# Y's first products and x times D at scan steps 0 and 1, direction 0's delta products in two parts, the context in two transfers

## Chip, cores and metric

One Trainium2 chip, the same program on its 8 cores, each with its own batch element and nothing exchanged between them. The metric is the device time of the slowest core in microseconds (us). The engines are named as the profile names them: PE is TensorE (PEld its weight loads), DVE is VectorE, ACT is ScalarE, POOL is GpSimd, SP is SyncE, which issues all transfers.

## What is computed

Two decoder layers on x of 8 x 256 x 256, with a context of 8 x 256 x 192: a bidirectional Mamba block, cross attention, a ternary linear layer, latent attention, a second cross attention and a low-rank feed-forward. The change lies in the Mamba block and in the loading of what the first cross attention reads. The reference, cut to that:

```python
def _mamba_inner(xz, conv_w, conv_b, x_proj_w, dt_w, dt_b, A_log, Dp):
    x, z = jnp.split(xz, 2, axis=1)
    x = jax.nn.silu(_causal_conv(x, conv_w, conv_b))
    x_dbl = jnp.einsum('bdl,ed->bel', x, x_proj_w)
    ...
    delta = jax.nn.softplus(jnp.einsum('brl,dr->bdl', dtr, dt_w) + dt_b[None, :, None])
    A = -jnp.exp(A_log)
    dA = jnp.exp(jnp.einsum('bdl,dn->lbdn', delta, A))
    dBu = jnp.einsum('bdl,bnl,bdl->lbdn', delta, Bm, x)
    ...
    def step(h, inp):
        dA_l, dBu_l, C_l = inp
        h = dA_l * h + dBu_l
        return (h, jnp.einsum('bdn,bn->bd', h, C_l))
    ...
    y = jnp.transpose(ys, (1, 2, 0)) + x * Dp[None, :, None]
    return y * jax.nn.silu(z)
```

The inner width is 512, the state has 16 entries, there are two directions.

## The kernel before

Every core holds everything in SBUF. The Mamba scan is done one state entry at a time, so there are 32 scan steps (`STEPS`): 16 for direction 0, 16 for direction 1. In one step a tile is 128 partitions x 1024 (4 channel blocks x 256 positions). Four engines work on it as a pipeline, each with an instruction order written out by hand, tied by semaphores:

- ACT makes the decay exp(delta * A) of a step (L670, four instructions), and for some steps the injection B * delta * x (L601).
- POOL makes the injection of the other steps (`inject_turned`, L452), multiplies the state by C for 24 of the 32 steps (`read_out`, L464), and in steps 3 and 5 makes delta times x of direction 1 (`soft_times_x`, L434). Behind the latter come the context's variance and its root (L481, L483).
- PE turns the injection of step s + 1 into PSUM while step s runs (`inject_step`, L1011, eight transposes), and adds the read-out of step s - 3 into the accumulator Y in PSUM (`sum_step`, L1030, eight transposes, `LAG` = 3).
- DVE runs the scan itself (L1514), and the read-out of the other 8 steps (L1539).

Side work is hung on the steps. `D_STEPS` = (2, 3, 5, 7) says behind which steps PE adds x times D, one channel block each (`x_times_d`, L1061, four products that the trace shows as eight instructions). Y is set to zero just before, at step 2, by two products (`y_begins`, L1056). Step 1 begins with 12 idle products (`keep_warm`, L851). DVE takes the context's statistics at step 3 (L1553) after a wait for `context_in`, their means and variances at step 4 (L1557), and right behind, also at step 4, scales two columns of the context's weights into `g_sc` (L1558, 128 x 2 elements, SBUF to SBUF). At step 7 it makes `c_shift` (L1561), for which ACT waits at step 9.

Ahead of the scan PE runs the x projection of direction 0, the delta products of direction 0 (L898, in `dt_products`, two halves of two products), the x projection of direction 1 (L893), a transpose of B (L907), and the delta products of direction 1. Softplus, du = delta * x, its transposes (L1005) and their copies to SBUF (DVE, L1492) follow; from these copies POOL makes the first injection (`inject_first`, L439). PE turns it in two halves, and the scan starts.

SP has one queue. After the C rows of direction 0 it issues the whole context group (lcols, the context, and seven weight matrices, 2517 KB), then the layers group, the rows and the mask (L388 to L391), then the C rows of direction 1.

Of the kernel before, what the change touches and what calls it, by code (L numbers as in the profile page):

```python
# [23 lines left out]
T = SEQ // P  # L24
# [26 lines left out]

SILU_ORDER = ((0, 1, 2, 3), (0, 2, 3, 1))
LAG = 3
D_STEPS = (2, 3, 5, 7)


DC = 192
# [13 lines left out]
for _name, _n in (("ln2_g", 2), ("ln2_b", 2), ("lnx_g", 2), ("lnx_b", 2), ("ln1_g", 2), ("ln1_b", 2), ("lnl_g", 2),  # L71
# [3 lines left out]
NLCOLS = sum(n for _, n in COLS.values())  # L75
# [8 lines left out]
IN_X, XP = 2 * DIN, CH * XD  # L84
CONTEXT = (("lcols", (P, NLCOLS)), ("ctx", (P, T, DC)), ("wk0", (P, 2, E0)), ("wv0", (P, 2, E0)), ("wq0", (P, 2, E0)),
           ("wq0t", (P, 2, DM)), ("wo0", (P, 2, DM)), ("wkv1", (P, 2, 2 * DM)), ("out_w", (P, CH, DM)))
LAYERS = (("wf", (P, 2, DM)), ("w_dq", (P, 2, LAT)), ("w_kv", (P, 2, LAT + ROPE)),
          ("uq_t", (DK, NH, LAT + 1)), ("uk_t", (DK, NH, LAT + 1)), ("uv_t", (DK, NH, LAT)), ("w_o", (DK, NH, DM)),
          ("fold_q", (P, NH, P)), ("wq1", (P, 2, DM)), ("wlkv1", (P, 2, 2 * DM)), ("wo1", (P, 2, DM)),
# [62 lines left out]
def chunks(ap):  # L152
# [1 line left out]
    return ap.rearrange("p (c l) -> p c l", c=CH)  # L154


SEMAPHORES = """x_in head_in in_x_in in_z_in proj_in_0 proj_in_1 context_in layers_in rows_in mask_in
    c_rows_0 c_rows_1 c_rows_2 c_stored out_stored b1_split b1_turned b1_saved
    consts pads diag_ready a_exped a_ready
    m_moments m_var m_rstd m_normed m_turned norm_t_saved  # L160
# [14 lines left out]
def decoder_kernel(nc, dram):  # L175
    with ExitStack() as stack:
# [188 lines left out]
        @block.sync  # L365
        def _(sp):
            sp.dma_start(x_sb[:, :, :], dram["x"].rearrange("p (t d) -> p t d", t=T)).then_inc(s["x_in"], 16)
            sp.dma_start(region["head"][:, :], dram["head"]).then_inc(s["head_in"], 16)
            sp.dma_start(region["inproj"][:, 0:IN_X], dram["inproj"][:, 0:IN_X]).then_inc(s["in_x_in"], 16)

            sp.wait_ge(s["in_x_in"], 16)
            sp.dma_start(region["inproj"][:, IN_X:2 * IN_X], dram["inproj"][:, IN_X:2 * IN_X]).then_inc(s["in_z_in"], 16)
            for d in range(2):
                for lo, n in ((d * XP, XP), (2 * XP + d * DIN, DIN)):
                    sp.dma_start(region["proj"][:, lo:lo + n], dram["proj"][:, lo:lo + n]).then_inc(s[f"proj_in_{d}"], 16)
            for d in range(2):

                sp.wait_ge(s["xdbl_saved"], d + 1)
                sp.dma_start(c_dram[d], xdbl[RANK + NSTATE:RANK + NSTATE + NPOOL, d, :]).then_inc(s["c_stored"], 16)
                sp.wait_ge(s["c_stored"], 16 * (d + 1))  # L380
                for g, (lo, hi) in enumerate(C_GROUPS):
                    src = c_dram[d:d + 1, lo:hi, :].partition_broadcast(P).rearrange("p a n l -> p (a n) l")
                    if d:

                        sp.wait_ge(s["read_pool"], hi)
                    sp.dma_start(c_rows[:, lo:hi, :], src).then_inc(c_in[g], 16)
                if d == 0:
                    sp.dma_start(region["context"][:, :], dram["context"]).then_inc(s["context_in"], 16)  # L388
                    sp.dma_start(region["layers"][:, :], dram["layers"]).then_inc(s["layers_in"], 16)
                    sp.dma_start(rows[:, :], dram["rows"].partition_broadcast(P).rearrange("p a n -> p (a n)")).then_inc(s["rows_in"], 16)  # L390
                    sp.dma_start(mask_u8[:, :], dram["mask"]).then_inc(s["mask_in"], 16)  # L391
            for t in range(T):
                sp.wait_ge(s["x_added"], 5 * T + t + 1)
                sp.dma_start(dram["out"].rearrange("p (t d) -> p t d", t=T)[:, t, :], x_sb[:, t, :]).then_inc(s["out_stored"], 16)
            sp.wait_ge(s["out_stored"], 16 * T)
# [432 lines left out]
        def _(pe):  # L828
# [19 lines left out]
            def keep_warm(n, bank):  # L848

                for _ in range(n):  # L850
                    pe.matmul(bank[:, 0:SEQ], spin[:, 0:P], spin, start=True, stop=True, skip_group_check=True)  # L851
# [37 lines left out]
            def x_proj(d, lo=0, hi=CH):  # L889
                for i in range(lo, hi):  # L890
                    c = SILU_ORDER[d][i]
                    pe.wait_ge(s["xc_ready"], d * CH + i + 1)
                    last = pe.matmul(BK[6][0:XD, 0:SEQ], xp_w[:, d, c, :], xc[d][:, c, :], start=i == 0, stop=i == CH - 1)  # L893
                if hi == CH:
                    last.then_inc(s["xproj_mm"], 1)
# [12 lines left out]
                                        ident[RANK:RANK + 2 * NSTATE, RANK:RANK + 2 * NSTATE])  # L908
                last.then_inc(s["bt_mm"], 1)

            def dt_products(d):
                for h in range(2):
                    for c in range(2 * h, 2 * h + 2):
                        last = dt_proj(DT[d][:, c * SEQ:(c + 1) * SEQ], d, c)
                    last.then_inc(s["dt_mm"], 1)
# [8 lines left out]
            z_product(1, 1)  # L924
            pe.wait_ge(s["xdbl_saved"], 1)
            pe.wait_ge(s["conv_sum"], 2 * (CH - 1))
            dt_products(0)
            pe.wait_ge(s["proj_in_1"], 32)
            x_proj(1)
            b_turned(0)  # L930
            pe.wait_ge(s["xdbl_saved"], 2)
            dt_products(1)
# [2 lines left out]
            def spare_begins(name):  # L935
                k = job(name)

                if k:
                    pe.wait_ge(s["spare_saved"], k)
                if name == "qb":  # L940
                    pe.wait_ge(s["context_in"], 16)
                elif name == "c_turn":
                    pe.wait_ge(s["c_normed"], T)
                elif name in ("du_0", "du_1"):
                    pe.wait_ge(s["du_ready"], 2 + ("du_0", "du_1").index(name) + 1)
                elif name == "ternary":
                    pe.wait_ge(s["abs_done"], 1)
# [96 lines left out]
            for h in range(2):  # L1044
                pe.wait_ge(s["du_ready"], h + 1)
                du_turn(0, h, half(D[0], h)).then_inc(s["du_turned"], 1)
            b_turned(1)
            for h in range(2):
                pe.wait_ge(s["inject_pool"], h + 1)
                pe.wait_ge(s["du_t_saved"], 2)  # L1050
                injected(0, 2 * h, 2 * h + 2)

            def y_begins():
                for t in range(T):

                    pe.matmul(half(Y, t), spin[:, 0::2], spin.unsqueeze(1).broadcast_to([P, 2, SEQ]), start=True, stop=False, skip_group_check=True)  # L1056

            def x_times_d(c):
                for t in range(T):
                    for d in range(2):  # L1060
                        pe.matmul(half(Y, t)[:, c * P:(c + 1) * P], xc[d][:, c, t * P:(t + 1) * P], d_diag[:, d, c, :], start=False, stop=False, skip_group_check=True)  # L1061

            for step in range(STEPS):
                if step == 1:
                    keep_warm(12, CB)
                if step + 1 < STEPS:
                    inject_step(step + 1)
                if by_vector(step):
                    c_row(step)
                if step == 2:  # L1070
                    y_begins()
                    pe.wait_ge(s["diag_ready"], 2)
                if step >= LAG:
                    sum_step(step - LAG)
                if step in D_STEPS:
                    x_times_d(D_STEPS.index(step))
                if step in FILLED:
                    spare_with(step)
# [830 lines left out]
```

## Time and profile before

| what | us |
|---|---|
| median of 3 runs | 208.07 |
| lowest and highest of them | 207.16, 209.03 |
| the profiled execution, its own time | 206.52 |
| its span on the slowest core (core 2) | 204.7 |
| spans of the 8 cores | 202.2 to 204.7 |
| PE busy in the span of core 2 | 186.4 (91%) |
| DVE busy | 149.6 (73%) |
| ACT busy | 132.2 (65%) |
| POOL busy | 115.3 (56%) |

A span runs from a core's first instruction to its last; the execution's own time is 1.8 us above the longest span. Idle time of an engine is shown with what ended it. Overlapping ends of neighbouring instructions come from the way in which ends are recorded.

### The profile page before, as it was taken

How to read it: one execution, taken by the hardware profiler on the slowest of the kernel's cores; microseconds unless marked ns; L12 is line 12 of the kernel's file. 1: busy time of each engine (PE TensorE's matmuls, PEld its weight loads, DVE VectorE, ACT ScalarE, POOL GpSimd, SP SyncE). 2: the span in 40 equal slices, each digit the busy share in tenths (PEclk: the TensorE clock that was granted, in tenths of full speed). 3: DMA queues.
4: the chain of work that ended last, by engine and by line, in shares of the span. 5: the costliest groups of instructions: out<-in, count | busy, mean ns of one | idle time of the engine just before them, and what ended most of it. 6: DMA issues, size and time to landing. Idle time of an engine off the chain costs nothing.

```text
span 204.7 us, 3513 instructions; the slowest of 8 cores (202.2 to 204.7 us)
## 1 busy us (share of the span) xinstructions
PE 186.4 (91%) x1289; PEld 144.8 (71%) x1289; DVE 149.6 (73%) x231; ACT 132.2 (65%) x323; POOL 115.3 (56%) x130
## 2 busy tenths in 40 slices
PE   7889869948999999999999999999879999989994
PEld 5646657946999788788988786676555578466573
DVE  3294569999689999999999648963796445585522
ACT  3556799990599999999988023354487234584171
POOL 1596099999299999999999841400233020062020
PEclk9999999995799999999999999999999999999999
DMA  5470999997120004000000000000000000000001
GB/s 146 113 208 12 216 274 342 332 337 230 52 102 3 0 0 157 2 0 3 0 0 3 0 0 0 0 5 0 0 0 3 2 0 0 3 0 0 3 0 51
DMA packets 2802, 13.30 MB, mean 65 GB/s; under 512 B 330, under 2 KB 994, under 8 KB 2530
## 3 DMA queue, kind: packets, MB, share of 16 engines
q1 hardware_dynamic: 2786, 13.09, 21.3%
q8 instruction: 10, 0.16, 0.3%
q14 instruction: 6, 0.05, 0.1%
HBM read 12.80 MB, written 0.29 MB: 64 GB/s over the span
## 4 chain that ended last, share of the span: by engine, by line
PE 59%; DVE 10%; ACT 5%; issue 1%; DVEq 0%; ACTq 0%
PE ps L1030 12%; PE ps L1011 12%; PE ps L1245 3%; PE ps L999 2%; PE ps L971 2%; PE ps L1320 2%; ACT delta_region L722 2%; PE ps L1367 2%; PE ps L1103 2%; DVE state L1514 2%; DVE stats_sb L1599 2%; PE ps L1258 1%; DVE x_sb L1615 1%; DVE negm L1690 1%; ACT b_region L722 1%
## 5 line engine op out<-in xcount | busy, mean ns | idle before, releaser
L464 POOL TENSOR_TENSOR ro_region<-state,b_region 128x1024 f32<-128x1024 f32 x20 | 47.3, 2375 | 0.3 <-PE ps L1030 0.3
L1011 PE MATMUL ps<-head_sb,inject 128*128 128x128 f32 x256 | 35.3, 282 | 6.7 <-DVE state L1514 4.6
L670 ACT ACTIVATE soft_region<-delta_region,a_neg 128x255 f32<-128x255 f32 x96 | 40.2, 507 | 0.0
L1011 PEld LDWEIGHTS ps<-head_sb,inject 128*128 128x128 f32 x256 | 29.8, 146 | 10.6 <-ACT inject L601 4.2
L1514 DVE TENSOR_TENSOR_SCAN state<-soft_region,ps 128x1024 f32<-128x1024 f32 x16 | 35.8, 2272 | 0.8 <-PE ps L1011 0.7
L1030 PE MATMUL ps<-head_sb,ro_region 128*128 128x128 f32 x256 | 34.2, 279 | 0.0
L1030 PEld LDWEIGHTS ps<-head_sb,ro_region 128*128 128x128 f32 x256 | 29.2, 144 | 3.0 <-issue 2.0
L506 POOL TENSOR_TENSOR x_sb<-x_sb,rows 128x512 f32<-128x512 f32 x4 | 5.2, 1295 | 33.4 <-DVE ro_region L1592 19.2
L452 POOL TENSOR_SCALAR inject<-inproj_sb,bt 128x512 f32<-128x512 f32 x34 | 23.2, 701 | 0.1
L1514 DVE TENSOR_TENSOR_SCAN state<-b_region,ps 128x1024 f32<-128x1024 f32 (+1 forms) x9 | 18.2, 2037 | 2.0 <-PE ps L1011 1.2
L601 ACT ACTIVATE inject<-inproj_sb,bt 128x512 f32<-128x512 f32 x28 | 18.7, 721 | 0.0
L1514 DVE TENSOR_TENSOR_SCAN soft_region<-soft_region,ps 128x1024 f32<-128x1024 f32 x8 | 18.2, 2270 | 0.6 <-ACT soft_region L670 0.3
L851 PE MATMUL ps<-ones 128*128 128x256 bf16 x92 | 14.0, 308 | 1.0 <-POOL eps_c L402 1.0
L670 ACT ACTIVATE b_region<-delta_region,a_neg 128x255 f32<-128x255 f32 x32 | 13.6, 507 | 0.0
L689 ACT ACTIVATE var_sb<-moments_sb,eps_c 128x1 f32<-128x1 f32 x10 | 2.9, 294 | 16.5 <-DVE moments_sb L1601 16.5
L851 PEld LDWEIGHTS ps<-ones 128*128 128x128 bf16 x92 | 9.9, 111 | 4.6 <-POOL eps_c L402 1.0
L464 POOL TENSOR_TENSOR ro_region<-soft_region,b_region 128x1024 f32<-128x1024 f32 x4 | 9.6, 2389 | 4.8 <-PE ps L1030 4.8
L542 POOL TENSOR_SCALAR delta_region<-delta_region,rinv_sb 128x512 f32<-128x512 f32 x4 | 2.7, 695 | 13.7 <-DVE rinv_sb L1718 13.7
L722 ACT ACTIVATE delta_region<-ps,negm 128x256 f32<-128x256 f32 x16 | 7.4, 481 | 3.5 <-DVE negm L1704 3.4
L1477 DVE SCALAR_TENSOR_TENSOR xc_region<-ps,head_sb,xc_region 128x256 f32<-128x256 f32 x18 | 7.2, 475 | 2.8 <-ACT xc_region L558 2.8
L1245 PE MATMUL ps<-head_sb,delta_region 128*128 128x128 f32 x48 | 7.4, 284 | 1.8 <-DVE delta_region L1738 0.9
L1245 PEld LDWEIGHTS ps<-head_sb,delta_region 128*128 128x128 f32 x48 | 5.1, 141 | 4.5 <-DVE delta_region L1738 1.8
(285 smaller groups left out, 355.7 us busy)
## 6 DMA issues: line engine op xcount, KB each, us to landing
layers_sb<-layers_dram SPq DMA_DIRECT2D x1, 4072.0 KB, 29.5
context_sb<-context_dram SPq DMA_DIRECT2D x1, 2517.0 KB, 17.0
b_region<-c_scratch SPq DMA_DIRECT2D x2, 768.0 KB, 6.8
inproj_sb<-inproj_dram SPq DMA_DIRECT2D x2, 512.0 KB, 5.4
b_region<-c_scratch SPq DMA_DIRECT2D x2, 512.0 KB, 4.6
proj_sb<-proj_dram SPq DMA_DIRECT2D x2, 256.0 KB, 6.1
b_region<-c_scratch SPq DMA_DIRECT2D x2, 256.0 KB, 4.6
rows<-rows_dram SPq DMA_DIRECT2D x1, 512.0 KB, 29.6
```

What stands on the lines that cost most here:

```text
L452: last = pool.tensor_scalar(inject[:, step % INJ, :].rearrange("p (t e) -> p t e", t=T)[:, t, :], du_t[d][:, t, :], bt[:, d, t, n:n + 1], ...
L464: pool.tensor_tensor(chunks(readout[:, step % RO, :]), chunks(state[step % HBUF]), c_rows[:, n:n + 1, :].broadcast_to([P, CH, SEQ]), ALU.m ...
L506: pool.tensor_tensor(x_sb[:, :, :], x_sb[:, :, :], row(name).unsqueeze(1).broadcast_to([P, T, DM]), ALU.add).then_inc(s["x_biased"], 1)
L601: return act.activation(dst, src, ACT.Copy, scale=scale)
L670: last = act.activation(chunks(decay[step % DBUF])[:, c, lo:hi], chunks(delta[d])[:, c, lo:hi], ACT.Exp, scale=a_neg[:, d, at:at + 1])
L722: act.activation(pexp_of(quad)[:, r * keys:(r + 1) * keys], sp[:, r * keys:(r + 1) * keys], ACT.Exp, scale=scale, bias=negm_of(quad)[:, r: ...
L851: pe.matmul(bank[:, 0:SEQ], spin[:, 0:P], spin, start=True, stop=True, skip_group_check=True)
L1011: last = pe.transpose(INJECT[step % 2][:, c * SEQ + t * P:c * SEQ + (t + 1) * P], inject[:, step % INJ, t * DIN + c * P:t * DIN + (c + 1) ...
L1030: last = pe.matmul(half(Y, t)[:, c * P:(c + 1) * P], chunks(readout[:, step % RO, :])[:, c, t * P:(t + 1) * P], ident[:, :], start=False, ...
L1245: last = pe.transpose(turned_in(quad)[:, at:at + P], pexp_of(quad)[:, r * keys + kc * P:r * keys + (kc + 1) * P], ident[:, :])
L1477: dve.scalar_tensor_tensor(out=xc[d][:, c, :], in0=xpad[c][:, at:at + SEQ], scalar=tap, in1=xc[d][:, c, :], op0=ALU.mult, op1=ALU.add).the ...
L1514: dve.tensor_tensor_scan(state[step % HBUF][:, lo:hi][:, way], decay[step % DBUF][:, lo:hi][:, way], INJECT[step % 2][:, lo:hi][:, way], 0 ...
```

## The change

Four edits:

1. `D_STEPS` becomes (0, 1, 3, 5), and `y_begins` moves ahead of step 0. After the transpose of B of direction 1, PE runs 5 idle products, waits for the copies of du (`du_t_saved`), begins Y, and then, for each half, turns the first injection and adds half of channel block 0 of x times D. Block 1 is added at the head of step 1, blocks 2 and 3 behind steps 3 and 5.
2. The idle products at step 1 go from 12 to 6.
3. The second half of direction 0's delta products is moved behind direction 1's x projection.
4. The context group is issued as two transfers: first lcols and the context (426 of its columns), with the semaphore `context_in`, then all the weights, with a new semaphore `context_w_in` that PE waits for at the job "qb" (step 9).

```diff
-D_STEPS = (2, 3, 5, 7)
+D_STEPS = (0, 1, 3, 5)
...
+IN_C = NLCOLS + T * DC
...
-                    sp.dma_start(region["context"][:, :], dram["context"]).then_inc(s["context_in"], 16)
+                    sp.dma_start(region["context"][:, 0:IN_C], dram["context"][:, 0:IN_C]).then_inc(s["context_in"], 16)
+                    sp.dma_start(region["context"][:, IN_C:], dram["context"][:, IN_C:]).then_inc(s["context_w_in"], 16)
...
-            def dt_products(d):
-                for h in range(2):
+            def dt_products(d, halves=(0, 1)):
+                for h in halves:
...
-            dt_products(0)
+            dt_products(0, (0,))
             pe.wait_ge(s["proj_in_1"], 32)
             x_proj(1)
+            dt_products(0, (1,))
             b_turned(0)
...
                 if name == "qb":
                     pe.wait_ge(s["context_in"], 16)
+                    pe.wait_ge(s["context_w_in"], 16)
...
             b_turned(1)
+            keep_warm(5, CB)
+            pe.wait_ge(s["du_t_saved"], 2)
+            y_begins()
+            pe.wait_ge(s["diag_ready"], 2)
             for h in range(2):
                 pe.wait_ge(s["inject_pool"], h + 1)
-                pe.wait_ge(s["du_t_saved"], 2)
                 injected(0, 2 * h, 2 * h + 2)
+                x_times_d(0, (h,))
...
                 if step == 1:
-                    keep_warm(12, CB)
+                    x_times_d(1)
+                    keep_warm(6, CB)
                 if step + 1 < STEPS:
                     inject_step(step + 1)
                 if by_vector(step):
                     c_row(step)
-                if step == 2:
-                    y_begins()
-                    pe.wait_ge(s["diag_ready"], 2)
                 if step >= LAG:
                     sum_step(step - LAG)
-                if step in D_STEPS:
+                if step >= 2 and step in D_STEPS:
                     x_times_d(D_STEPS.index(step))
```

What this does to the order on PE is seen at three places. First, PE ahead of the scan, from the last z product (on `inproj_sb`) over the delta products and x projections (on `proj_sb`) to the transposes of du. Before:

```order
L885 MATMUL ps<-inproj_sb,norm_t 128x512
L898 MATMUL ps<-xdbl,proj_sb 128x256 x4
L893 MATMUL ps<-xc_region,proj_sb 96x256 x4
L907 MATMUL ps<-head_sb,xdbl 128x32 x2
L898 MATMUL ps<-xdbl,proj_sb 128x256 x4
L1005 MATMUL ps<-head_sb,delta_region 128x128 x8
```

With the change:

```order
L888 MATMUL ps<-inproj_sb,norm_t 128x512
L901 MATMUL ps<-xdbl,proj_sb 128x256 x2
L896 MATMUL ps<-xc_region,proj_sb 96x256 x4
L901 MATMUL ps<-xdbl,proj_sb 128x256 x2
L910 MATMUL ps<-head_sb,xdbl 128x32 x2
L901 MATMUL ps<-xdbl,proj_sb 128x256 x4
```

Two delta products stand behind the x projection that was behind them.

Second, PE from the transpose of B of direction 1 (`xdbl`) to step 2; `inject` is the injection, `ones` the idle products (256 columns) and Y's start (512 columns), `d_diag` x times D. Before:

```order
L907 MATMUL ps<-head_sb,xdbl 128x32 x2
L1011 MATMUL ps<-head_sb,inject 128x128 x16
L851 MATMUL ps<-ones 128x256 x12
L1011 MATMUL ps<-head_sb,inject 128x128 x16
L999 MATMUL ps<-xdbl,head_sb 128x256
L1056 MATMUL ps<-ones 128x512 x2
L1061 MATMUL ps<-d_diag,xc_region 128x128 x4
```

With the change:

```order
L910 MATMUL ps<-head_sb,xdbl 128x32 x2
L854 MATMUL ps<-ones 128x256 x5
L1055 MATMUL ps<-ones 128x512 x2
L1016 MATMUL ps<-head_sb,inject 128x128 x4
L1060 MATMUL ps<-d_diag,xc_region 128x128 x2
L1016 MATMUL ps<-head_sb,inject 128x128 x4
L1060 MATMUL ps<-d_diag,xc_region 128x128 x2
L1016 MATMUL ps<-head_sb,inject 128x128 x8
L1060 MATMUL ps<-d_diag,xc_region 128x128 x4
L854 MATMUL ps<-ones 128x256 x6
L1016 MATMUL ps<-head_sb,inject 128x128 x16
L1004 MATMUL ps<-xdbl,head_sb 128x256
```

Ahead of step 2's injection there stand a whole block of x times D and 6 idle products where there were 12 idle products; behind step 2's C row nothing is left.

Third, PE at steps 6 to 8: the turn of direction 1's du (`delta_region`), then the injection, the sum of read-outs (`ro_region`) and x times D. Before:

```order
L1005 MATMUL ps<-head_sb,delta_region 128x128 x4
L1011 MATMUL ps<-head_sb,inject 128x128 x8
L1030 MATMUL ps<-head_sb,ro_region 128x128 x8
L1061 MATMUL ps<-d_diag,xc_region 128x128 x4
L1011 MATMUL ps<-head_sb,inject 128x128 x8
```

With the change:

```order
L1010 MATMUL ps<-head_sb,delta_region 128x128 x4
L1016 MATMUL ps<-head_sb,inject 128x128 x8
L1035 MATMUL ps<-head_sb,ro_region 128x128 x8
L1016 MATMUL ps<-head_sb,inject 128x128 x8
L1035 MATMUL ps<-head_sb,ro_region 128x128 x8
```

Step 7 has lost its block of x times D, so step 9's injection follows the sum directly.

## Rows read from the trace of the kernel before

**Rows 1.** Cores: span and mean granted clock of each.

```profile
core 2: 204.7 us, clock 0.983
...
core 5: 202.2 us, clock 0.992
...
core 7: 203.8 us, clock 0.992
```

**Rows 2.** Core 4, DVE timeline: start, us, instruction [idle before it <-releaser].

```profile
41.77 0.62 DVE L1553 BATCH_NORM_STATS2 c_stats_sb<-context_sb 128x6 f32<-128x192 f32 x2 [2.45 <-DMA context_sb<-context_dram]
```

**Rows 3.** Core 2, DVE timeline, steps 1 to 10.

```profile
29.95 4.47 DVE L1514 TENSOR_TENSOR_SCAN state<-soft_region,ps 128x1024 f32<-128x1024 f32 x2 [0.36 <-PE ps L1011]
...
38.16 2.27 DVE L1514 TENSOR_TENSOR_SCAN state<-b_region,ps 128x1024 f32<-128x1024 f32 x1
...
40.48 4.06 DVE L1558 TENSOR_SCALAR g_sc<-context_sb 128x2 f32<-128x2 f32 x1
44.45 4.45 DVE L1514 TENSOR_TENSOR_SCAN state<-soft_region,ps 128x1024 f32<-128x1024 f32 x2
...
56.77 4.46 DVE L1514 TENSOR_TENSOR_SCAN state<-soft_region,ps 128x1024 f32<-128x1024 f32 x2 [0.35 <-PE ps L1011]
```

**Rows 4.** Core 2, POOL timeline, first injection and steps 4 and 5.

```profile
25.51 1.85 POOL L439 TENSOR_SCALAR inject<-inproj_sb,bt 128x256 f32<-128x256 f32 x4 [6.61 <-DVE inproj_sb L1492]
...
38.55 2.42 POOL L464 TENSOR_TENSOR ro_region<-soft_region,b_region 128x1024 f32<-128x1024 f32 x1
40.88 2.42 POOL L464 TENSOR_TENSOR ro_region<-state,b_region 128x1024 f32<-128x1024 f32 x1
43.20 1.32 POOL L434 TENSOR_TENSOR delta_region<-delta_region,xc_region 128x512 f32<-128x512 f32 x1
```

**Rows 5.** Core 5, DVE timeline, step 4.

```profile
39.91 2.27 DVE L1514 TENSOR_TENSOR_SCAN state<-b_region,ps 128x1024 f32<-128x1024 f32 x1
...
42.24 0.14 DVE L1558 TENSOR_SCALAR g_sc<-context_sb 128x2 f32<-128x2 f32 x1
```

**Rows 6.** Core 5, POOL timeline, the read-out of step 4, behind that of step 3.

```profile
42.26 2.38 POOL L464 TENSOR_TENSOR ro_region<-state,b_region 128x1024 f32<-128x1024 f32 x1 [0.59 <-DVE state L1514]
```

**Rows 7.** Core 2, PE timeline.

```profile
22.18 1.99 PE L898 MATMUL ps<-xdbl,proj_sb 97*128 97x256 f32 x8 [0.28 <-DVE xdbl L1502]
...
29.68 1.47 PE L851 MATMUL ps<-ones 128*128 128x256 bf16 x12
30.99 1.04 PE L1011 MATMUL ps<-head_sb,inject 128*128 128x128 f32 x8
...
34.01 0.60 PE L1056 MATMUL ps<-ones 128*128 128x512 bf16 x2
34.45 1.05 PE L1061 MATMUL ps<-d_diag,xc_region 128*128 128x128 f32 x8
35.34 1.04 PE L1011 MATMUL ps<-head_sb,inject 128*128 128x128 f32 x8
...
46.88 1.94 PE L1011 MATMUL ps<-head_sb,inject 128*128 128x128 f32 x8 [3.47 <-DVE state L1514]
...
69.43 1.06 PE L1011 MATMUL ps<-head_sb,inject 128*128 128x128 f32 x8 [0.24 <-DVE state L1514]
```

**Rows 8.** Core 4, PE timeline, the same instruction as the last row of rows 7.

```profile
68.62 1.06 PE L1011 MATMUL ps<-head_sb,inject 128*128 128x128 f32 x8 [0.24 <-DVE state L1514]
```

**Rows 9.** Core 4, DVE timeline, steps 5 and 6.

```profile
44.68 4.46 DVE L1514 TENSOR_TENSOR_SCAN state<-soft_region,ps 128x1024 f32<-128x1024 f32 x2
```

**Rows 10.** Core 7, POOL timeline, start of the first injection (two of its four instructions).

```profile
27.28 0.93 POOL L439 TENSOR_SCALAR inject<-inproj_sb,bt 128x256 f32<-128x256 f32 x2 [7.40 <-DVE inproj_sb L1492]
```

**Rows 11.** Core 2, DMA issues: KB each, us from issue to landing.

```profile
context_sb<-context_dram SPq DMA_DIRECT2D x1, 2517.0 KB, 17.0
```

**Rows 12.** Core 2, what SP's queue waited for: us in total, times, longest.

```profile
SPq L385 <- POOL ro_region L464: 12.7, 1, 12.7
```

**Rows 13.** Core 2, windows: length, busy of PE, PEld, DVE, ACT, POOL, then PEclk, DMA share, GB/s.

```profile
44.00:54.00 10.00, 7.12 (x32) 6.17 (x33) 8.49 (x6) 2.62 (x6) 6.44 (x8) 0.66 0.67 211
```

More of the change, by code:

```diff
@@ L154, in chunks @@
     return ap.rearrange("p (c l) -> p c l", c=CH)
-SEMAPHORES = """x_in head_in in_x_in in_z_in proj_in_0 proj_in_1 context_in layers_in rows_in mask_in
+SEMAPHORES = """x_in head_in in_x_in in_z_in proj_in_0 proj_in_1 context_in context_w_in layers_in rows_in mask_in
     c_rows_0 c_rows_1 c_rows_2 c_stored out_stored b1_split b1_turned b1_saved
@@ L1046, in _ @@
                 du_turn(0, h, half(D[0], h)).then_inc(s["du_turned"], 1)
-            b_turned(1)
-            for h in range(2):
-                pe.wait_ge(s["inject_pool"], h + 1)
-                pe.wait_ge(s["du_t_saved"], 2)
-                injected(0, 2 * h, 2 * h + 2)
             def y_begins():
@@ L1056, in y_begins, with x_times_d @@
                     pe.matmul(half(Y, t), spin[:, 0::2], spin.unsqueeze(1).broadcast_to([P, 2, SEQ]), start=True, stop=False, skip_group_check=True)
-            def x_times_d(c):
-                for t in range(T):
+            def x_times_d(c, tiles=range(T)):
+                for t in tiles:
                     for d in range(2):
                         pe.matmul(half(Y, t)[:, c * P:(c + 1) * P], xc[d][:, c, t * P:(t + 1) * P], d_diag[:, d, c, :], start=False, stop=False, skip_group_check=True)
+            b_turned(1)
+            keep_warm(5, CB)
+            pe.wait_ge(s["du_t_saved"], 2)
+            y_begins()
+            pe.wait_ge(s["diag_ready"], 2)
+            for h in range(2):
+                pe.wait_ge(s["inject_pool"], h + 1)
+                injected(0, 2 * h, 2 * h + 2)
+                x_times_d(0, (h,))
             for step in range(STEPS):
                 if step == 1:
-                    keep_warm(12, CB)
+                    x_times_d(1)
+                    keep_warm(6, CB)
                 if step + 1 < STEPS:
```

## Prediction

> **What bounds the kernel now.** Read the cores first. Spans run from 202.2 to 204.7 us, and the longest, core 2, is 2.5 us over core 5 [rows 1]. The profiled execution took 206.52 us, 1.8 over the longest span, and lies 1.55 under the median of the runs shown (208.07). So I ask what makes one core late, and then whether the change removes it.
>
> Then the timelines of DVE and POOL around scan step 4, where the cores differ. On core 4, DVE stood idle 2.45 us for the context's transfer [rows 2]: the whole group of 2517 KB has to land before two statistics instructions may run, and it needs 17.0 us even on core 2 [rows 11]. On core 2 there was no such wait. There the next thing went wrong: the tiny `g_sc` took 4.06 us [rows 3], where the same instruction on core 5 took 0.14 [rows 5]. I read a lock between DVE and POOL from this. On core 2, POOL was in the read-out of step 3 (38.55 to 40.97) when `g_sc` came at 40.48; read-out 4 followed without a gap, then the product L434, which ended at 43.20 + 1.32 = 44.52 [rows 4], and `g_sc` ended at 40.48 + 4.06 = 44.54. Three tensor-by-tensor instructions of POOL in one row held it up, and it got through where they ended. On core 5, POOL had finished read-out 3 at 42.26 - 0.59 = 41.67 [rows 6], scan 4 ended at 39.91 + 2.27 = 42.18 [rows 5], and `g_sc` slipped in while POOL waited for that scan. So what decides is who ends first: scan 4 on DVE, or read-out 3 on POOL. On core 2 scan 4 ended at 38.16 + 2.27 = 40.43 [rows 3], 0.54 us ahead of read-out 3. I call this 0.54 the lead. A core that waits for the context loses its lead, and so does not meet the lock. **The two waits exclude each other.**
>
> Behind the stall, PE had been idle 3.47 us and its next transposes took 1.94 us for eight instead of 1.04 [rows 7]; from 44 to 54 us the granted clock was 0.66 of 2.4 GHz on average, so a good part of that stretch was at 1.2 GHz [rows 13]. Its price: core 2 started scan 5 at 44.45 and the injection of step 15 at 69.43, 24.98 us [rows 3, 7]; core 4 went the same way in 68.62 - 44.68 = 23.94 [rows 8, 9]. That is 1.04 us.
>
> **The change part by part**, on core 2's trace, whose front is early, then carried to the latest core.
>
> Delta products in two parts. Two products of direction 0 go behind the x projection of direction 1, which ends earlier by their time. What PE gains is its idle 0.28 us for DVE's copy of that projection [rows 7]: the two delta products (half of what eight instructions take in 1.99, about 0.9) now cover it. All that follows starts 0.28 earlier: du's transposes, their copies, POOL's first injection, ACT's exponentials. Bounds: 0 (if softplus of the second half becomes late) to 0.28; I take -0.28, as that softplus ran only behind the first half and a table load, about when the products are now due. DVE and POOL move together, so the lead is unchanged.
>
> Filling ahead of step 0. The 5 idle products cost 5 x (30.99 - 29.68)/12 = 0.55 us, Y's two products 34.45 - 34.01 = 0.44, a block of x times D 35.34 - 34.45 = 0.89, half a block 0.45 [rows 7]. They lie in PE's waits for POOL's injections, the first of which starts at 25.51 [rows 4], 0.93 for each half. I cost them at nothing: each half of four transposes (about 0.45) plus half a block (0.45) is 0.90, under POOL's 0.93. If that cover went, the first scan would be late by at most 0.2.
>
> Step 1. Before the injection of step 2 there stood 12 idle products, 1.31 us. Now there stand 0.89 + 6 x 0.109 = 1.55. The injection would start at 30.99 + 0.24 = 31.23, end at 32.27, and reach DVE at about 32.37. DVE is ready for scan 2 at 29.95 + 4.47/2 = 32.18 [rows 3, 7]. Scan 2 is late by 0.2, between 0.1 and 0.3. DVE is busy from there to scan 4, so this is taken from the lead: 0.54 - 0.2 = 0.34. Later blocks and Y's start leave steps 2 and 7 (0.44 + 0.89, and 0.89).
>
> The context in two transfers. The first piece is 426 of some 4,900 columns, about 218 KB, in front of everything that made 2517 KB take 17.0 us [rows 11]. Even at the whole group's pace behind the same C rows it lands long before 37.6. DVE's wait of 2.45 on core 4 goes [rows 2]. The one issue more on SP delays what is behind it (layers, rows, the mask, the C rows of direction 1) by about half a microsecond, and SP then stands 12.7 us for POOL [rows 12]: nothing. The weights keep their time; PE's second wait, at step 9, comes 20 us after they are there. What is late next is the point: with the context early, every core at full clock keeps its lead. A lead of 0.34 needs to be over about 0.2 (0.09 of overlap between POOL's two records, 40.97 against 40.88, and 0.08 for a semaphore, core 5's 42.18 to 42.26) for POOL to go on without a gap [rows 4 to 6]. So `g_sc` meets the lock on all such cores, from about 40.7 to POOL's 44.52, 3.8 us. Bounds: 0.14 [rows 5] and 4.06 [rows 3]. I take 3.8, nearest to the row with a lead.
>
> The Trainium skill (SBUF — State Buffer, Who interferes with whom) names this pair: a `tensor_scalar` of DVE in a mode that uses two ports and an instruction of GpSimd share a port, and whoever issues first holds it for its whole instruction. By that rule taken to the letter the block would end with read-out 3, 0.3 us instead of 3.8. Core 2's row speaks against that: 4.06 us, over three instructions of POOL [rows 3, 4].
>
> Relief on PE behind the stall. x times D at step 7 (0.89) stood in PE's row where DVE waited 0.35 for it at step 9 [rows 3, 7]. Bounds 0 and 0.89; I take -0.4, since DVE and ACT are nearly gapless from there on.
>
> The sum for a core as core 2: 204.7 - 0.28 - 0.4 = 204.0; its stall is there before and after. But now the latest core has it too. Core 7's first injection starts at 27.28, 1.77 behind core 2's 25.51 [rows 4, 10]. 204.0 + 1.77 = 205.8, and with the 1.8 around the span **207.6 us**: 1.1 over this execution, and 0.5 under the median of the runs, in which I suspect the stall has hit late cores too. Its own range is 206.4 (no fall of the clock behind the stall, -1.04, on the latest core) to 208.7.
>
> **The rivals.**
>
> A: the lock is escaped. If the injection of step 2 is later than I take it, by 0.15 more, or the lock ends with one instruction, `g_sc` costs nothing. Core 5 is the picture: 202.2 with a first half like that. Its read-out 3 ended at 41.67 against core 2's 40.97, so its front is 0.7 later, and its POOL stood 0.59 for scan 4 [rows 4, 6], of which some 0.5 goes on a core at full clock. So 202.2 - 0.7 - 0.5 - 0.28 = 200.7 for the early core, + 1.77 + 1.8 = **204.3 us**. For it: the margin is only 0.34 - 0.2 = 0.14 us. Against it: the sum above.
>
> B: slower. PE at 1.2 GHz for longer. With Y's start and two blocks gone from steps 2 to 7, PE is emptier ahead of the stall, and the clock could fall before POOL's row ends. A step needs an injection and a sum on PE, at half clock 1.94 each, 3.9 us, against some 2.25 of DVE: 1.65 per step. The mechanism bites from the second step at 1.2 GHz beyond those seen; with two steps more it gives 207.6 + 3.3 = **210.9 us**. For it: PE's clock was down on core 2 right behind 3.47 us of idling [rows 7, 13]. Against it: the whole of that fall cost only 1.04 us, and what is moved was done there before the stall, at full speed.
>
> C: the context's first piece lands no sooner (transfers share the engines). Then the DVE waits stay, the stall stays with core 2, and only -0.28 and some relief are left: 206.52 - 0.5 = 206.0, or 207.6 against the median.
>
> **How the numbers follow.** The stall on the latest cores 0.55, A 0.30, B 0.10, C 0.05. The predicted time is that of the likeliest, 207.6 us. The range runs from A's to the middle between the forecast and B: 203.8 to 209.3. Within 1% of 208.07 (206.0 to 210.15; a measurement of this kernel tells about 1% from no change) lie the stall and C, less a little at the edges: 0.54. Faster: A and the lower edge, 0.36. Slower: B, 0.10.
>
> **What would show it.** `g_sc` at 3.5 to 4.1 us on the cores at full clock, ending with POOL's L434; no wait of DVE for the context; the first injections 0.28 earlier, with no idle PE ahead of direction 1's delta products; a wait of about 0.2 ahead of scan 2; PE idle for over 3 us ahead of step 7's injection. `g_sc` at 0.14 us on the latest core would make the forecast wrong and A right.

## The result, and the profile after

The median of 20 runs of the changed kernel is 210.23 us, that of the kernel before, timed beside it, 207.84. The ratio of the paired times is 1.0074 (95% interval 1.0043 to 1.0105): **slower by 0.7%**. Both medians count all executions, while the ratio leaves out those in a slower state of the chip, 9 of the changed kernel's 20; the median of its other 11 is 209.70. I had forecast 207.6, or 0.2% under the 208.07 that I knew. The ratio is within 1% as I thought likeliest, but it went the other way. The time also lies above my number, by 2.6 us (2.1 with the 209.70), and outside my range.

The profiled execution took 209.74 us, where that of before took 206.52. The cores come first, as in [rows 1]: span and granted clock.

```profile
core 2: 204.9 us, clock 0.981
core 3: 206.8 us, clock 0.983
core 4: 208.0 us, clock 0.975
```

That of before was a fast one: its 206.52 lies under the lowest of the 20 runs timed beside the change, 206.9. The longest span is 208.0 instead of 204.7, while core 2, on which I had worked out my sum, is where it was (204.9 against 204.7). So two things are to be explained: why core 2 gained nothing, and why another core is 3.1 us later.

DVE's timeline on core 2, which answers to [rows 3]. Columns are start, duration, instruction, and in brackets the idle time before it.

```profile
30.20 4.71 DVE L1521 TENSOR_TENSOR_SCAN state<-soft_region,ps 128x1024 f32<-128x1024 f32 x2 [0.28 <-PE ps L1016]
...
38.11 0.61 DVE L1560 BATCH_NORM_STATS2 c_stats_sb<-context_sb 128x6 f32<-128x192 f32 x2
38.64 2.27 DVE L1521 TENSOR_TENSOR_SCAN state<-b_region,ps 128x1024 f32<-128x1024 f32 x1
40.83 0.22 DVE L1564 BATCH_NORM_AGGREGATE c_moments_sb<-c_stats_sb 128x2 f32<-128x6 f32 x2
40.97 3.79 DVE L1565 TENSOR_SCALAR g_sc<-context_sb 128x2 f32<-128x2 f32 x1
44.67 4.45 DVE L1521 TENSOR_TENSOR_SCAN state<-soft_region,ps 128x1024 f32<-128x1024 f32 x2
...
53.35 0.15 DVE L1568 SCALAR_TENSOR_TENSOR c_shift<-c_moments_sb,c_rstd_sb 128x2 f32<-128x2 f32 x1
```

POOL's timeline on the same core, which answers to [rows 4].

```profile
25.77 1.84 POOL L442 TENSOR_SCALAR inject<-inproj_sb,bt 128x256 f32<-128x256 f32 x4 [6.22 <-DVE inproj_sb L1499]
...
38.83 2.35 POOL L467 TENSOR_TENSOR ro_region<-soft_region,b_region 128x1024 f32<-128x1024 f32 x1
41.15 2.35 POOL L467 TENSOR_TENSOR ro_region<-state,b_region 128x1024 f32<-128x1024 f32 x1
43.47 1.26 POOL L437 TENSOR_TENSOR delta_region<-delta_region,xc_region 128x512 f32<-128x512 f32 x1
```

The reader is to see the forecast lock: scan 4 ends at 38.64 + 2.27 = 40.91, read-out 3 at 38.83 + 2.35 = 41.18, the lead is 0.27. POOL goes on without a gap, and `g_sc` ends at 40.97 + 3.79 = 44.76 with POOL's third instruction (43.47 + 1.26 = 44.73). This stands on **all eight cores**, at 3.78 to 3.83 us; before, it stood on core 2 alone of the eight, at 4.06 [rows 3]. No core waits for the context any more. Its first piece landed in 11.8 us even on the latest core:

```profile
context_sb<-context_dram SPq DMA_DIRECT2D x1, 2304.0 KB, 18.9
context_sb<-context_dram SPq DMA_DIRECT2D x1, 213.0 KB, 11.8
```

PE's timeline on core 2, which answers to [rows 7].

```profile
22.43 1.99 PE L901 MATMUL ps<-xdbl,proj_sb 97*128 97x256 f32 x8
...
47.09 1.94 PE L1016 MATMUL ps<-head_sb,inject 128*128 128x128 f32 x8 [3.21 <-DVE state L1521]
...
68.97 1.06 PE L1016 MATMUL ps<-head_sb,inject 128*128 128x128 f32 x8 [0.24 <-DVE state L1521]
```

PE is idle for 3.21 us behind the lock and its next eight transposes take 1.94 us, as before; the granted clock from 44 to 54 us is 0.66 again:

```profile
44.00:54.00 10.00, 6.91 (x29) 5.96 (x30) 8.70 (x6) 2.67 (x7) 6.64 (x8) 0.66 0.71 220
```

**A measure that takes the front out.** From POOL's first injection to the end of the span I call the path. Before, core 2's is 204.7 - 25.51 = 179.19 us [rows 1, 4]. After, it is 204.9 - 25.77 = 179.13 on core 2. The latest core started that much later:

```profile
28.83 1.39 POOL L442 TENSOR_SCALAR inject<-inproj_sb,bt 128x256 f32<-128x256 f32 x3 [9.31 <-DVE inproj_sb L1499]
```

So on core 4 the path is 208.0 - 28.83 = 179.17. With `g_sc` locked the path is 179.1 to 179.2 on six of these nine cores (core 2 before, all eight after); the other three are cores 3, 6 and 7 after, with 178.9, 179.4 and 178.3. The change did not make it longer; it brought it to every core, the latest among them. Before, the cores on which `g_sc` slipped in had less: core 7 203.8 - 27.28 = 176.5 [rows 1, 10], and core 4, which waited 2.45 us for the context [rows 2], 177.5 (its first injection, from the same view, at 27.13, its span 204.6).

### The profile page after: what moved, and what is told of

Read it like the earlier page. It is cut to its first block, busy times and chain, and to the rows that moved or that the text cites. A ratio compares the mean times of both kernels' runs of the same rounds, so it can differ in the third digit from the quotient of the medians.

```text
span 208.0 us, 3511 instructions; the slowest of 8 cores (204.9 to 208.0 us)
## 1 busy us (share of the span) xinstructions
PE 187.7 (90%) x1288; PEld 144.8 (70%) x1288; DVE 149.6 (72%) x231; ACT 132.2 (64%) x323; POOL 115.2 (55%) x130
## 4 chain that ended last, share of the span: by engine, by line
PE 52%; DVE 11%; ACT 10%; issue 2%; DVEq 0%; ACTq 0%
PE ps L1016 9%; PE ps L1035 9%; PE ps L1252 3%; DVE state L1521 3%; ACT soft_region L673 2%; PE ps L1004 2%; PE ps L1327 2%; ACT delta_region L725 2%; PE ps L1374 2%; PE ps L1110 2%; PE ps L976 2%; DVE stats_sb L1606 1%; PE ps L1265 1%; DVE x_sb L1622 1%; DVE negm L1697 1%
```

## Experiments

My theory was that `g_sc`'s lock on the latest core is the whole cost, made general by the split of the context, and that it sits on POOL's row of tensor-by-tensor instructions. The rivals were that the split itself (transfers, PE's second wait) costs it, that the moved products do, or that the fall of the clock behind the stall does.

**e1_gsc_on_pool.** The changed kernel, with `g_sc` computed by POOL behind `c_rstd` instead of by DVE:

```diff
-dve.tensor_scalar(g_sc[:, :], lcols[...], sc_attn0, None, ALU.mult).then_inc(s["gq_scaled"], 1)
 ...
+pool.wait_ge(s["context_in"], 16)
+pool.tensor_scalar(g_sc[:, :], lcols[...], sc_attn0, 1.0, ALU.mult, ALU.mult).then_inc(s["gq_scaled"], 1)
```

> The changed kernel with g_sc made by POOL behind the root of the context's variance, instead of by DVE at step 4. Lock theory: no DVE instruction stands for POOL at step 4 any more; from POOL's first injection (L442) to the end of the span a core needs 175 to 176.5 us instead of 179.1, PE's clock stays at 2.4 GHz behind step 6, and the time falls to 204 to 205.5 us, ratio to before 0.98 to 0.99. Rival (the products moved into the head of the scan and into step 1 are what costs): the time stays at the changed kernel's, ratio about 1.007, whatever g_sc does.

Measured: ratio 0.9866 (0.9812 to 0.992). Core 3, the latest, DVE and then POOL:

```profile
39.98 2.27 DVE L1523 TENSOR_TENSOR_SCAN state<-b_region,ps 128x1024 f32<-128x1024 f32 x1
42.16 0.22 DVE L1566 BATCH_NORM_AGGREGATE c_moments_sb<-c_stats_sb 128x2 f32<-128x6 f32 x2
42.30 4.43 DVE L1523 TENSOR_TENSOR_SCAN state<-soft_region,ps 128x1024 f32<-128x1024 f32 x2
...
49.94 1.30 DVE L1569 SCALAR_TENSOR_TENSOR c_shift<-c_moments_sb,c_rstd_sb 128x2 f32<-128x2 f32 x1
```

```profile
47.24 0.19 POOL L488 TENSOR_SCALAR g_sc<-context_sb 128x2 f32<-128x2 f32 x1
```

Scan 5 starts right behind the statistics, and the multiplication costs POOL 0.19 us. Core 3's first injection is at 27.10 and its span 202.6: the path is 175.5, 3.6 us shorter than with the lock, and the clock doesn't fall behind step 6. All eight cores have 175.5 to 175.8. So in the changed kernel the lock with what follows it costs about 3.6 us (2.7 on core 7, whose path was 178.3). The split itself and the moves can't be the cost, since both are in this kernel. `c_shift` took 1.30 us for the same two columns; I come back to it below.

**e3_split_alone.** The kernel before, with the context in two transfers (the fourth edit of the diff and nothing else).

> The kernel before with edit 4 alone, the context in two transfers. Lock theory: DVE's wait for the context is gone on all cores; cores whose clock is full at the start of the scan show g_sc at 3.5 to 4.1 us and 179 us from POOL's first injection to the end; cores whose clock falls at 28 to 33 us arrive late enough and show it at 0.14 us and about 176. The slowest core is one with the lock: ratio to before 1.003 to 1.008. Rival (the transfer's wait was the cost, and taking it away is a gain): ratio 0.99, g_sc mostly short.

Measured: 1.0048 (1.0015 to 1.008). One tile's instructions, `g_sc`, on core 3 and then on core 4 of this kernel:

```profile
L1561 DVE TENSOR_SCALAR g_sc<-context_sb x1: 4050/4050/4050, 41.8 to 41.8; 128x2 f32<-128x2 f32 x1
```

```profile
L1561 DVE TENSOR_SCALAR g_sc<-context_sb x1: 133/133/133, 44.0 to 44.0; 128x2 f32<-128x2 f32 x1
```

Cores 3 and 5 met the lock (paths 206.0 - 26.85 = 179.15 and 205.9 - 26.83 = 179.07). On the other six the clock had fallen at 26 to 36 us, and a slower PE holds DVE back so that POOL ends first (ahead of scan 2, DVE waits 1.22 us for PE on core 4, 0.34 on core 3): core 4's path is 203.9 - 27.67 = 176.2. The window of core 4:

```profile
26.00:36.00 10.00, 7.85 (x54) 6.52 (x53) 6.36 (x7) 9.71 (x22) 8.33 (x12) 0.83 1.02 271
```

One part of the expectation missed: the latest core of this execution is core 1 (206.3), and it had no lock. It is the latest by its front, and its path is 206.3 - 29.74 = 176.6.

```profile
29.74 1.38 POOL L441 TENSOR_SCALAR inject<-inproj_sb,bt 128x256 f32<-128x256 f32 x3 [9.80 <-DVE inproj_sb L1495]
```

The split alone makes the kernel slower by 0.5%, and the lock stands on two cores instead of one. That these 0.5% come from the lock is argued: in the one execution whose trace is kept, the locked cores were 0.3 us short of being the latest.

**e4_moves_alone.** The changed kernel with the context in one transfer again: edits 1 to 3 alone.

> The changed kernel without edit 4: one context transfer again, edits 1 to 3 kept. Lock theory: cores on which the context lands late wait for it at step 3 (up to 2.5 us) and have g_sc at 0.14 us; cores on which it lands in time have the lock and 3.8 us; ratio 0.995 to 1.005. Rival (edits 1 to 3 cost by themselves): ratio 1.007 or more also where no core shows the lock.

Measured: 1.0015 (0.9981 to 1.0048), no difference. Only core 4 met the lock (3.78 us); six cores waited for the context, core 2 the longest, 3.25 us, the others 1.6 to 2.4. Core 2, DVE:

```profile
42.98 0.62 DVE L1558 BATCH_NORM_STATS2 c_stats_sb<-context_sb 128x6 f32<-128x192 f32 x2 [3.25 <-DMA context_sb<-context_dram]
```

That core is the latest (207.3 - 27.30 = 180.0), with the clock at 0.66 from 44 to 54 us. On core 3 neither happened, and the path is 175.3. Its lead was 0.20 us (scan 4 ended at 39.47 + 2.27 = 41.74, read-out 3 at 39.58 + 2.36 = 41.94), and `g_sc` took 0.17: at such a lead the lock is just missed, as the forecast had put it. The two waits exclude each other here too, and without the split the latest core loses to the transfer about what it loses to the lock with it. Core 5 waited 2.4 us, its PE stood idle 3.45 before step 7's injection, and the clock fell (0.83 from 44 to 54 us); core 4 of the kernel before waited 2.45 [rows 2], its PE stood idle 2.79, and the clock stayed at 1.00.

**e5_scalar_between.** The changed kernel, with one tiny `tensor_scalar` on POOL between read-outs 3 and 4, on two columns that nobody reads. It asks what ends the lock.

```diff
+if step == 5:
+    pool.tensor_scalar(half_c[:, 12:14], half_c[:, 12:14], 1.0, 1.0, ALU.mult, ALU.mult)
 if step and not by_vector(step - 1):
     read_out(step - 1)
```

> The changed kernel with one tiny tensor_scalar more on POOL (2 columns of a constant, times 1) between the read-outs of steps 3 and 4. If the lock is passed on from one tensor-by-tensor instruction of POOL to the next and is let go where another kind of instruction comes between, g_sc ends with read-out 3: about 0.4 us instead of 3.8, and the ratio is about that of g_sc moved away, 0.98 to 0.99. If it is let go only where POOL stands idle, or after L437 for another reason, g_sc stays at 3.8 us or more and the ratio at 1.007.

Measured: 0.9841 (0.9782 to 0.99). Core 2, POOL and DVE:

```profile
41.59 2.39 POOL L467 TENSOR_TENSOR ro_region<-soft_region,b_region 128x1024 f32<-128x1024 f32 x1
43.93 0.21 POOL L478 TENSOR_SCALAR half_c<-half_c 128x2 f32<-128x2 f32 x1
44.08 2.38 POOL L467 TENSOR_TENSOR ro_region<-state,b_region 128x1024 f32<-128x1024 f32 x1
```

```profile
43.75 0.25 DVE L1567 TENSOR_SCALAR g_sc<-context_sb 128x2 f32<-128x2 f32 x1
```

`g_sc` came while read-out 3 ran, waited 0.25 us for its end, and went through in the gap that the tiny instruction made. On six cores it took 0.25 to 0.26 us, and the path of cores 0 to 3 is 175.5 (core 0: 202.5 - 27.03). Cores 6 and 7 of this execution have 179, with a granted clock of 0.84 from 160 to 184 us (a window of core 6), far behind the stretch that is in question; why it fell there I leave open. Three tensor-by-tensor instructions in a row hold DVE for 3.8 us; one of them with another kind behind it holds it only until its own end.

**e6_warm_in_stall.** The changed kernel with 26 idle products on PE at step 5, to keep the clock up through the stall: how much of the 3.6 us is the clock's?

```diff
+if step == 5:
+    keep_warm(26, CB)
```

> The changed kernel with 26 idle products more on PE behind step 5's block of x times D, 2.8 us of them, in the stretch in which PE waits for DVE's scan 5. The lock is untouched: g_sc stays at 3.8 us on all cores. If the fall of the clock behind the stall costs the 1.0 us that cores 2 and 4 of the kernel before differ by, PE's clock stays at 2.4 GHz from 44 to 54 us, the way from POOL's first injection to the end is 178.1 us instead of 179.1, and the ratio to before is 1.002 to 1.004. If the fall is what the change costs as a whole (the clock theory), the ratio is under 0.995.

Measured: 1.0127 (1.0062 to 1.0191), slower than the change itself: **a miss**. Core 3, PE, DVE and POOL:

```profile
44.99 3.00 PE L854 MATMUL ps<-ones 128*128 128x256 bf16 x26
48.37 1.06 PE L1016 MATMUL ps<-head_sb,inject 128*128 128x128 f32 x8 [0.37 <-DVE state L1523]
...
58.13 1.28 PE L1016 MATMUL ps<-head_sb,inject 128*128 128x128 f32 x8 [3.12 <-DVE state L1523]
```

```profile
53.61 2.18 DVE L1570 SCALAR_TENSOR_TENSOR c_shift<-c_moments_sb,c_rstd_sb 128x2 f32<-128x2 f32 x1
```

```profile
53.41 2.36 POOL L467 TENSOR_TENSOR ro_region<-soft_region,b_region 128x1024 f32<-128x1024 f32 x1 [1.22 <-PE ps L1035]
```

The stall's end worked as meant: the transposes took 1.06 us instead of 1.94. But DVE then came to `c_shift` while POOL's read-out ran, and the instruction took 2.18 us, ending with it (53.61 + 2.18 = 55.79 against 53.41 + 2.36 = 55.77); in the changed kernel it took 0.15. PE stood idle 3.12 us behind that. The path is 207.2 - 27.03 = 180.2. So a second lock took the place of the fallen clock, and the clock's own price was not isolated. The profiled execution (209.15 us) is the lowest of the three on which the ratio rests (the others 210.02 and 212.14), so its trace doesn't show all that the ratio holds.

**e9_split_gsc_on_pool** (the kernel before, split, `g_sc` on POOL as in e1), **e7_both_on_pool** (the changed kernel, `g_sc` and `c_shift` on POOL) and **e8_before_both_on_pool** (the kernel before with both, one transfer). In the last two POOL computes `c_shift` in two instructions (the diff leaves out `g_sc`, as in e1):

```diff
-if step == 7:
-    dve.wait_ge(s["c_rstd"], 1)
-    dve.scalar_tensor_tensor(out=c_shift[:, :], in0=c_moments[:, :, 0], scalar=-1.0, in1=c_rstd[:, :], op0=ALU.mult, op1=ALU.mult)...
+pool.wait_ge(s["c_rstd"], 1)
+pool.tensor_tensor(c_shift[:, :], c_moments[:, :, 0], c_rstd[:, :], ALU.mult).then_inc(s["c_rstd"], 1)
+pool.wait_ge(s["c_rstd"], 2)
+pool.tensor_scalar(c_shift[:, :], c_shift[:, :], -1.0, 1.0, ALU.mult, ALU.mult).then_inc(s["c_shifted"], 1)
```

> The kernel before with edit 4 (the context in two transfers) and g_sc on POOL; edits 1 to 3 are not in it. Against the changed kernel with g_sc on POOL (ratio 0.987) it prices edits 1 to 3 where there is no lock. If they give only the 0.25 us ahead of the scan, plus the clock's fall at 28 to 33 us on some cores (about 0.3 us of the end), the ratio is 0.988 to 0.992. If the gain came from edits 1 to 3 and the lock only hid it, the ratio is 0.997 or more.

> The changed kernel with g_sc and c_shift both on POOL, behind c_rstd. c_shift is there some 2.5 us sooner, and ACT, which stands over 4 us for it ahead of step 9, goes on sooner. ACT limits DVE from there to about 66 us, PE limits from about 70 us on: the way from POOL's first injection falls from 175.6 to between 174 and 175.3 us, ratio to before 0.978 to 0.985. If PE alone limits, nothing comes of it beyond g_sc's: 0.987.

> The kernel before with g_sc and c_shift on POOL and nothing else. The lock is gone, DVE's wait for the whole context stays (up to 2.5 us on cores where it lands late), so the slowest core gains less than with the transfer split: ratio 0.985 to 0.997. If the split is worth nothing where there is no lock, the ratio is that of both on POOL in the changed kernel.

Measured: e9 0.9944 (0.9903 to 0.9986), above the expected 0.988 to 0.992, though the interval reaches into it; e7 0.9839 (0.979 to 0.9888); e8 0.9919 (0.988 to 0.9957), both as expected. Paths: e9 175.55 on core 2 (203.4 - 27.85), but 176.7 on core 0 (203.0 - 26.29), whose clock fell at 28 to 34 us, as on six cores of e3. e7 174.7 on core 6 (203.8 - 29.07), 0.8 under e1's. e8 176.5 on core 1, which still waited 2.0 us for the context, and 174.6 on core 4, which waited 0.3. e7 and e8 ran on one chip and differ by the four edits alone: without any lock the change is worth 0.8% there, with intervals that just touch.

**e10_split_both_on_pool** and **e11_all_edits_both_on_pool**, run side by side: the split and both small instructions on POOL, without and with edits 1 to 3 (e11 is e7's kernel once more). What are edits 1 to 3 worth, once the lock is gone?

> The kernel before with edit 4 and both g_sc and c_shift on POOL, without edits 1 to 3; on the same chip as the next run, which has them. No lock and no DVE wait for the context on any core. From POOL's first injection to the end 174.7 us at full clock and about 175.8 where PE's clock falls at 28 to 33 us. If edits 1 to 3 are worth 0.25 us ahead of the scan and the avoided fall, this run's ratio is 0.002 to 0.006 above the next one's; if they are worth nothing, the ratios are equal.

> The changed kernel with g_sc and c_shift on POOL, the kernel of the run e7, on the same chip as e10. Ratio 0.980 to 0.987, 174.7 us from POOL's first injection to the end on every core, no core with a fall of the clock at 28 to 33 us.

Measured: e10 0.9876 (0.9835 to 0.9918), e11 0.99 (0.9868 to 0.9932). I had expected e11 ahead by 0.2 to 0.6%, and at 0.980 to 0.987; it missed both. The intervals overlap and the order is the other way: inconclusive. The same kernel measured 0.9839 as e7, so differences of 0.6% between chips are not told apart here. In the traces the worth is there on single cores (e10's core 0, with a fallen clock in front, 202.0 - 25.89 = 176.1; the full-clock cores of both 174.6 and 174.7), but not on the latest one. The latest core of e11, POOL:

```profile
27.62 1.84 POOL L442 TENSOR_SCALAR inject<-inproj_sb,bt 128x256 f32<-128x256 f32 x4 [7.61 <-DVE inproj_sb L1505]
...
47.75 0.19 POOL L488 TENSOR_TENSOR c_shift<-c_moments_sb,c_rstd_sb 128x2 f32<-128x2 f32 x1
```

The version that beats both kernels is the change with `g_sc`, or both instructions, on POOL: ratios of 0.984 to 0.990 in e1, e7 and e11.

## Why the prediction went wrong, step by step

**The bound and the mechanism: right.** The two waits exclude each other, the split takes away the one, and `g_sc` meets the lock on every core: 3.8 us forecast, 3.78 to 3.83 measured. e1 and e5, which remove nothing but the lock, show what it costs; e3 shows it on two cores by the split alone. The numbers on its way held, but for one, the cores' own fronts (below). DVE's scan 2 is late by 4.71 - 4.47 = 0.24 (0.2 forecast), the lead is 0.27 (0.34), PE's idle time ahead of direction 1's delta products is gone, and the stretch from the first delta product to POOL's first injection went from 25.51 - 18.04 = 7.47 to 25.77 - 18.54 = 7.23 us (first starts from PE's timelines), -0.24 for a forecast of -0.28.

One half of why the lock became general is not in the forecast. Before, cores 0, 1 and 4 waited for the context, and cores 3, 5, 6 and 7 had a granted clock of 0.83 from 26 to 36 us; none of these seven met the lock. Such a fall stands on 20 of the 40 cores in the profiles of the five kernels without edits 1 to 3 (before, e3, e8, e9, e10), and on 2 of 56 with them (cores 4 and 5 of e5, low elsewhere too). So the split took away the one protection, the wait for the context, and the moved products the other. Each edit alone left most cores unlocked (e3 locked two, e4 one); the two together locked all eight.

The Trainium skill (SBUF — State Buffer, Who interferes with whom) says that whoever issues first holds the port for its whole instruction. e5's trace agrees for a row cut by a `tensor_scalar`, 0.25 us. Over three tensor-by-tensor instructions in a row the trace says 3.8, and there the measurement decides.

**Relief on PE, -0.4: the first step that failed.** It measured 0. It was there at first: from POOL's first injection to the injection of step 15 PE took 69.43 - 25.51 = 43.92 us before [rows 4, 7] and 68.97 - 25.77 = 43.20 after, 0.72 less. Then DVE waited for ACT at scan 15. Core 2, the changed kernel:

```profile
72.04 2.29 DVE L1521 TENSOR_TENSOR_SCAN soft_region<-soft_region,ps 128x1024 f32<-128x1024 f32 x1 [1.00 <-ACT soft_region L673]
```

The kernel before, same view, core 2 and then core 4:

```profile
71.82 2.29 DVE L1514 TENSOR_TENSOR_SCAN soft_region<-soft_region,ps 128x1024 f32<-128x1024 f32 x1 [0.31 <-ACT soft_region L670]
```

```profile
71.69 2.29 DVE L1514 TENSOR_TENSOR_SCAN soft_region<-soft_region,ps 128x1024 f32<-128x1024 f32 x1 [1.00 <-ACT soft_region L670]
```

On core 2 it is 1.00 us instead of 0.31, so that the scan starts at 72.04 - 25.77 = 46.27 behind the first injection, against 71.82 - 25.51 = 46.31. Between its bounds of 0 and 0.89 the term had its lower end. My reason, "DVE and ACT are nearly gapless from there on", was an argument for 0: an engine that is full takes no relief from its neighbour. Core 4 of before, a late core, already waited 1.00 us for ACT there, which I had not read. What ACT is late with I read only from the rows: its next work waits for `c_shift`, which stands 53.35 - 25.77 = 27.58 us behind the first injection after and 27.63 before (53.14, DVE's timeline of core 2 before). e7 bears this out where nothing locks `g_sc`: with `c_shift` made by POOL, scan 15 has no idle time ahead of it and starts 65.50 - 25.27 = 40.23 us behind core 2's first injection, against 68.24 - 25.56 = 42.68 in e1. In the changed kernel itself it was not tried.

```profile
65.50 2.28 DVE L1527 TENSOR_TENSOR_SCAN soft_region<-soft_region,ps 128x1024 f32<-128x1024 f32 x1
```

**The front of the latest core, +1.77: the second, and the largest.** I took the distance between cores from one profiled execution. In the changed kernel's it is 28.83 - 25.77 = 3.06. Core 4's PE waited longer for the transfer of the input projection, and behind the wait its granted clock fell, to 0.50 from 16 to 18 us, so that four products took 3.23 us instead of core 2's 1.98.

```profile
14.75 3.23 PE L888 MATMUL ps<-inproj_sb,norm_t 128*128 128x512 f32 x4 [2.14 <-DMA inproj_sb<-inproj_dram]
```

The same wait is 1.54 us on core 7 of before, with no fall behind it. Nothing suggests that the change made the difference: the latest first injection over the profiled executions of all kernels here lies between 27.10 (e1) and 29.74 (e3), with no order by edit: 27.3 in e4, 28.73 in e10, 27.62 in e11, and 27.85 in before's own split version with `g_sc` moved (e9). The three latest of all, 29.07 in e7, 29.74 in e3 and the 28.83 here, have such a fall of the clock. The latest core's excess varies by over 2 us from run to run, so one profile's 1.77 was a draw and should have stood in the range. Core 2's own front missed too: I had it 0.28 us earlier, at 25.23, and it came at 25.77, as the first delta product started 0.5 us later, at 18.54 instead of 18.04. So the latest first injection, 27.00 by my sum, was late by 1.83. With it the sum closes: 179.2 + 28.83 = 208.0, and 1.7 around the span gives the measured 209.74.

**The comparison with the median: the third.** By my own sum the changed kernel was 1.1 us over the profiled execution of before, which is 0.5%. I then set it against the median and called it 0.5 under, because I suspected that late cores had met the lock already in the other runs. Nothing shows that. The late cores in the profile of before (1, 4 and 7) paid less: 176.5 to 177.5, with a fallen clock in front or a wait for the context, against 179.2 with the lock. Measured is +0.74% of 207.84, or 1.5 us (0.9 to 2.2 by the interval). The 1.1 and the 0.4 of the relief that did not come add up to it, but that is luck: the 1.1 holds a front from one execution. The comparison execution against execution would have given the side.

**The rivals.** A, the escape of the lock, did not happen in the changed kernel, though its price was near: 204.3 forecast, and e1, where the lock is really gone, measured 204.69. B, a longer fall of the clock, did not happen either; on core 2 the fall was as before, at 0.66 in both, and the latest core's was no longer (0.83 from 44 to 64 us on cores 2 and 4 alike). The slower side came by the likeliest case's own terms, which I had not let reach so far. C was excluded by 11.8 us for the first piece. The price of the fallen clock, which I had put at 1.04 by the difference of cores 2 and 4, is not settled: e6 was to tell, and brought a second lock. From e7, which has neither lock, some 0.5 us is left for it: 179.15 - 174.7 = 4.45, less the 3.79 + 0.15 that DVE spends on the two instructions in the changed kernel. This is arithmetic on two traces. The cores of e4 give more. Over core 3 (175.3, no wait, full clock), cores 7 and 1 at full clock lose 1.5 and 1.8 us for waits of 1.6 and 1.8. Cores 0, 5 and 6, with 0.92 and 0.83 from 44 to 54 us, lose 0.5 to 0.6 beyond their waits, and core 2, with 0.66, 1.5 beyond its 3.25. So the price lies between 0.5 and 1.5 as an estimate, and no run separates it. The range's lower end of 203.8 was meant to be A's 204.3 and is 0.5 below it; nothing hangs on that.

## What to carry to other kernels

A wait that comes ahead of a tiny instruction can be what protects it. Before taking a wait away, look at what the engine does next and whom it meets there; and then at the latest core, since the kernel's time is that core's, and a stall that only early cores have costs nothing. A two-column instruction can be moved to the engine that locks it out (0.19 us there). The spread between cores has to be taken from several executions, or from its cause, not from one profile.

## What I had not expected of the hardware

- The lock is passed along a row. `g_sc`, 128x2, took 3.78 to 4.06 us over three of POOL's tensor-by-tensor instructions, 0.25 where a 0.21 us `tensor_scalar` stood behind the first, and 0.13 to 0.17 without one running.
- `c_shift`, a `scalar_tensor_tensor` of two SBUF inputs and two columns, took 0.15 us in the changed kernel, where POOL stood idle, 0.8 on the seven cores of before without the lock, 1.30 in e1 and 2.18 in e6, each of these ending with the read-out that POOL had running. So a core that escapes the first lock meets a bit of this one. It is met according to when DVE comes: faster work ahead of it makes it longer.
- How long PE stood idle did not tell whether the clock fell behind it. Idle times of 2.79 us (core 4 of before) and 2.89 (core 1 of e4) left it at 1.00, 3.45 (core 5 of e4) was followed by 0.83 from 44 to 54 us, but 2.38 on core 1 of e8 was followed by 0.50 from 46 to 48 us.
